# Two of three expert stages gather their rows by an index table; filler products close each norm

## The edit

In D and F the token rows are written once in token order by four plain transfers. DVE marks, for each of the 32 columns of slot numbers, the row and the half tile that it falls in; 32 accumulating PE products of these marks give a table that holds for each slot its token, destination and gate. POOL then gathers each tile by token number (two indirect transfers a tile) inside the tile loop. The per-tile routing steps on DVE go. Stage B keeps its scatter. The two choices of a token are added on DVE, before the turn, and all return transfers are issued without waiting for a buffer. The sum with `plus` moves from ahead of the loop into its tiles 1 to 4. Buffers D and F need no zero fill. Each norm ends with 8 extra products of 512 columns whose result is not read.

```diff
+    FILLING = 8
@@ norm_stage, TensorE
                     mm.then_inc(var_ready, 1)
+                for _ in range(FILLING):
+                    pe.matmul(ps[:, GROUP, :], consts["mean"][:, :], squared[:, 0, 0, :], start=True, stop=True)
@@ latent_attention, SyncE
-            zero_rows(sp, t["scratch_D_in"], zeros, slots_zeroed)
...
-            zero_rows(sp, t["scratch_B_in"], zeros, slots_zeroed)
-            zero_rows(sp, t["scratch_F_in"], zeros, slots_zeroed)
-            sp.wait_ge(slots_zeroed, 16 * len(MOE_CHOICES))
+            zero_rows(sp, cleared, zeros, rows_cleared)
+            sp.wait_ge(rows_cleared, 16)
@@ moe, SyncE
+            if SCATTER:
+                sp.wait_ge(scattered, 16 * KT)
+                for i in range(SLOTS):
+                    load(i)
+            else:
+                for g in range(NBLK):
+                    sp.wait_ge(s["tok_ready"], BT // 2 * (g + 1))
+                    sp.dma_start(rows_dram[g * BLK:(g + 1) * BLK, :].rearrange("(n p) d -> p n d", p=P),
+                                 y_tok[:, g * BT:(g + 1) * BT, :]).then_inc(s["y_stored"], 16)
+                sp.wait_ge(s["y_stored"], 16 * NBLK)
...
             for g in range(NBLK):
-                if g >= GATHERS:
-                    sp.wait_ge(s["back_ps"], g - GATHERS + 1)
                 for k in range(K):
...
+                    sp.dma_start(taken(g, k), from_tokens(g, k)).then_inc(back_loaded[g], 16)
@@ moe, GpSimd
+            def gather(i):
+                if i >= LOADS:
+                    pool.wait_ge(s["turned_ps"], i - LOADS + 1)
+                for h in range(H):
+                    at = i * H + h
+                    pool.indirect_dma_start(out=tile_in[:, i % LOADS, h, :], out_offset=None, in_=rows_dram,
+                                            in_offset=bass.IndirectOffsetOnAxis(ap=token_of[:, at:at + 1], axis=0))\
+                        .then_inc(tile_loaded[i % LOADS], 16)
...
+                pool.wait_ge(s["y_stored"], 16 * NBLK)
+                pool.wait_ge(s["tokens_ready"], 1)
+                for i in range(LOADS):
+                    gather(i)
+                fetch(RAWS - 1)
+                pool.wait_ge(s["dest_ready"], 1)
...
                 fetch(i)
+                if not SCATTER:
+                    gather(i)
                 store(i - RAWS)
@@ moe, TensorE
+            for r in range(KT) if not SCATTER else []:
+                pe.wait_ge(s["marked"], r // RUN + 1)
+                mm = pe.matmul(ps[:, 2, 0:K * HALVES], in_row[:, r, :], in_half[:, r, :, :].rearrange("p k n -> p (k n)"),
+                               start=r == 0, stop=r == KT - 1)
...
-                        for k in range(K):
-                            at = ((g % GATHERS) * K + k) * BT + n
-                            mm = pe.matmul(ps[:, 1 + C * (g % 2) + c, n * P:(n + 1) * P], taken[:, at, c * P:(c + 1) * P],
-                                           consts["ident"][:, :], start=k == 0, stop=k == K - 1)
+                        mm = pe.transpose(ps[:, 1 + C * (g % 2) + c, n * P:(n + 1) * P], taken(g, 0)[:, n, c * P:(c + 1) * P],
+                                          consts["ident"][:, :])
@@ moe, VectorE
+                for n in range(MARK_RUNS):
+                    cells = slice(n * RUN, (n + 1) * RUN)
+                    at_half = [P, RUN, HALVES]
+                    step(dve.tensor_tensor(in_half[:, cells, 0, :], count_c[:, 0:HALVES].unsqueeze(1).broadcast_to(at_half),
+                                           half_of[:, 2, cells].unsqueeze(2).broadcast_to(at_half), ALU.is_equal))
+                    if K == 2:
+                        step(dve.tensor_tensor(in_half[:, cells, 1, :], in_half[:, cells, 0, :],
+                                               gates[:, cells].unsqueeze(2).broadcast_to(at_half), ALU.mult))
+                    step(dve.tensor_tensor(in_half[:, cells, 0, :], in_half[:, cells, 0, :],
+                                           own[:, cells].unsqueeze(2).broadcast_to(at_half), ALU.mult))
+                    dve.tensor_tensor(in_row[:, cells, :], count_c[:, :].unsqueeze(1).broadcast_to([P, RUN, P]),
+                                      row_in[:, cells].unsqueeze(2).broadcast_to([P, RUN, P]), ALU.is_equal).then_inc(s["marked"], 1)
...
             for j in range(PIECES):
                 w_lo(0, j)
+            if not SCATTER:
+                find_rows()
...
+                if 1 <= i <= NBLK:
+                    add_more(i - 1)
...
+            def sum_up(g):
+                dve.wait_ge(back_loaded[g], 16 * K)
+                dve.tensor_tensor(taken(g, 0), taken(g, 0), taken(g, 1), ALU.add).then_inc(s["summed"], 1)
```

More of the change, by code:

```diff
@@ L209, in wait, with latent_attention @@
         engine.wait_ge(semaphore, value)
-def latent_attention(nc, consts, x, a, ctx_n, w_qkv, w_o, t, zeros, slots_zeroed, norm):
+def latent_attention(nc, consts, x, a, ctx_n, w_qkv, w_o, norm, cleared, zeros, rows_cleared):
     HP = 8
@@ L680, in moe @@
     N = E * KT
-    SLOTS, XC = slots_of(K), ROUTE[K]
-    DW = D + XC
-    FIRST_EXPERT, SWAP, OTHER = D, slice(D + 1, D + 3), slice(D + 3, D + 5)
+    SLOTS = slots_of(K)
     MOST = T // SLOT
@@ L696, in moe @@
     H = SLOT // P
-    GATHERS, ZS, LOADS = 2, 3, 3
+    HALVES = SLOTS * H
+    SCATTER = K == 1
+    DW = D + 1 if SCATTER else D
+    ZS, LOADS = 3, len(t["soft_tile_loaded"])
+    MARK_RUNS = 4
+    RUN = KT // MARK_RUNS
+    ROUND = 12582912.0
     BT = BLK // P
@@ L701, in moe @@
     wide = [P, TILES, E]
-    slots_dram, made_dram = t[f"scratch_{name}_in"], t[f"scratch_{name}_out"]
+    rows_dram, made_dram = t[f"scratch_{name}_in"], t[f"scratch_{name}_out"]
     with ExitStack() as stack:
@@ L709, in moe @@
         steps_c, tiles_c, part_c = sc.sb("steps_c", [P, MOST]), sc.sb("tiles_c", [P, SLOTS]), sc.sb("part_c", [P, 1])
[L710 removed]
+        token_c, slot_c, count_c = sc.sb("token_c", [P, TILES]), sc.sb("slot_c", [P, HALVES]), sc.sb("count_c", [P, P])
         small = [(router_w[:, :, :], t[f"{name}_router_w"]), (order[:, :], t["c_order"]), (tri[:, :], t["c_before"]),
[L712 removed]
+                 (token_c[:, :], t["c_token"]), (slot_c[:, :], t["c_slot"][:, 0:HALVES]), (count_c[:, :], t["c_count"]),
                  (steps_c[:, :], t["c_slots"][:, 0:MOST]), (tiles_c[:, :], t["c_tiles"][:, 0:SLOTS]), (part_c[:, :], t["c_part"])]
@@ L725, in moe @@
         norm([(dst, src, small_loaded) for dst, src in small])
[L727 to L738, removed]
-        row_of = sc.sb("row_of", [P, SLOTS], U32)
[L740 to L744, removed]
@@ L745, in moe @@
-        dest_of = sc.sb("dest_of", [P, SLOTS, H], U32)
+        row_of = sc.sb("row_of", [P, SLOTS], U32)
+        dest_of, token_of = sc.sb("dest_of", [P, HALVES], U32), sc.sb("token_of", [P, HALVES], U32)
+        gate_of = sc.sb("gate_of", [P, SLOTS, H, 1])
         y_tok = sc.sb("y_tok", [P, TILES, DW])
+        slot_of = sc.sb("slot_of", [P, KT], U32) if SCATTER else None
         raw = sc.sb("raw", [P, RAWS, ROW])
         w_split = sc.sb("w_split", [P, 2, 2, PIECES * PIECE], F32R)
+        with ExitStack() as routing:
+            rs = Scope(nc, routing, name)
+            logits_t = rs.sb("logits_t", [P, BLK])
+            score, left, index, keep, expd = (rs.sb(n, wide) for n in ("score", "left", "index", "keep", "expd"))
+            hot = rs.sb("hot", [P, E, K, TILES])
+            rowv = rs.sb("rowv", [P, 10, TILES])
+            colv = rs.sb("colv", [P, 5, G])
+            temp = rs.sb("temp", [P, 2])
+            ones_n = rs.sb("ones_n", [P, N])
+            cum, place = rs.sb("cum", [P, N]), rs.sb("place", [P, N])
+            per_e = rs.sb("per_e", [P, 5, E])
+            fits = rs.sb("fits", [P, E, MOST])
+            over = rs.sb("over", [P, SLOTS, E])
+            expert_f, row_f = rs.sb("expert_f", [P, SLOTS]), rs.sb("row_f", [P, SLOTS])
+            slot_f = rs.sb("slot_f", [P, KT])
+            half_of = rs.sb("half_of", [P, 3, KT])
+            row_in, own = rs.sb("row_in", [P, KT]), rs.sb("own", [P, KT])
+            in_row, in_half = (None, None) if SCATTER else (rs.sb("in_row", [P, KT, P]), rs.sb("in_half", [P, KT, K, HALVES]))
+            dest_f, back_f, token_f = (rs.sb(n, [P, HALVES]) for n in ("dest_f", "back_f", "token_f"))
@@ L757, in moe @@
         names = """by_expert_ps by_expert_ready logits_ps dve_step act_asked act_done maxima_ready maxima_all sums_ready sums_all
-                   ones_ready tok_ps tok_ready hot_ready prefix_ps rows_ready slots_ready plus_added
+                   ones_ready tok_ps tok_ready hot_ready prefix_ps rows_ready y_stored slots_ready marked table_ps tokens_ready plus_added
                    turned_ps hi_ready lo_ready w_hi_ready w_lo_ready hidden_ps active_ready product_ready
-                   h_hi_ready h_lo_ready out_ps z_ready chosen swapped routed dest_ready back_ps x_added"""
+                   h_hi_ready h_lo_ready out_ps z_ready dest_ready summed back_ps x_added"""
```

(125 more changed lines are left out.)

4 lines of the change are left out of this document (removed).

## What the kernel has to compute

```python
logits = xf @ gate_w.T
rw, sel = jax.lax.top_k(logits, TOP_K)                      # TOP_K = 2
rw = jax.nn.softmax(rw.astype(jnp.float32), axis=-1)
for e in range(E):                                          # E = 8
    we = jnp.sum(jnp.where(sel == e, rw, 0.0), axis=-1)
    h = jax.nn.silu(xf @ w1[e].T) * (xf @ w3[e].T)
    out = out + h @ w2[e].T * we[:, None]
```

## Where the time went without the edit

| | |
|---|---|
| time of the profiled execution | 3657.57 us |
| its span | 3655.7 us |
| PE busy | 2893.9 us, 79% |
| DVE busy | 2082.4 us, 57% |
| ACT busy | 1506.0 us, 41% |
| POOL busy | 979.5 us, 27% |
| granted PE clock, mean | 0.889 |
| wait of PE for the first tile of B | 31.8 us |
| PE idle between the norm and the router product of D | 7.7 us (8.4 in F, 7.7 in B) |
| last landing wait of PE in the return of D, F, B | 10.8, 10.7, 9.7 us |
| split of stage D's first weights on DVE (3 pieces) | 3.49 us, from 1539.66 |
| zero fill of buffer D issued | at 216.5 us |
| zero fills of buffers B and F issued | at 1065.3 and 1065.9 us |

### One profiled run, no edit

One profiled execution on the slowest core, in us unless ns is written; L12 is line 12 of the kernel. 1 busy time (PEld: TensorE's weight loads), 2 busy tenths in 40 slices (PEclk: granted clock), 3 DMA queues, 4 the chain that ended last, 5 costly groups with the idle time before them and its releaser, 6 DMA issues. The chain is left out here.

```text
span 3655.7 us, 42769 instructions
## 1 busy us (share of the span) xinstructions
PE 2893.9 (79%) x14730; PEld 1697.0 (46%) x14730; DVE 2082.4 (57%) x3914; ACT 1506.0 (41%) x2123; POOL 979.5 (27%) x584
## 2 busy tenths in 40 slices
PE   6999999999995669459878799999729960069989
PEld 3554555545542543159842333333229940034457
DVE  4555555555542335548744688788338838843266
ACT  2444444444443334236524255555516630022254
POOL 1565555655663320133300000000043310001100
PEclk7999999999997789679988699999869985579999
DMA  1020000000032420146410000000036510010060
GB/s 33 5 74 2 4 6 2 4 6 6 0 81 73 140 74 1 52 156 222 151 59 1 12 4 5 1 5 2 2 141 222 208 58 7 1 18 35 23 231 24
DMA packets 87478, 196.48 MB, mean 54 GB/s; under 512 B 20235, under 2 KB 62603, under 8 KB 79384
## 3 DMA queue, kind: packets, MB, share of 16 engines
q0 software_dynamic: 18480, 108.86, 8.3%
q1 hardware_dynamic: 67432, 85.24, 7.8%
q10 hardware_dynamic: 1408, 0.32, 0.0%
HBM read 144.73 MB, written 48.13 MB: 53 GB/s over the span
## 5 line engine op out<-in xcount | busy, mean ns | idle before, releaser
L640 POOL TENSOR_TENSOR A_key_sums<-A_key_sums,A_probs 128x1024 f32<-128x1024 f32 (+1 forms) x224 | 527.0, 2372 | 228.1 <-ACT A_probs L541 228.1
L541 ACT ACTIVATE A_probs<-A_banks 128x512 f32<-128x512 f32 (+1 forms) x576 | 329.6, 597 | 387.4 <-PE A_banks L462 385.1
L590 DVE TENSOR_REDUCE A_part_max<-A_banks 128x1 f32<-128x367 f32 x768 | 354.0, 531 | 156.8 <-PE A_banks L383 155.5
L1869 DVE TENSOR_REDUCE F_part_max<-F_banks 128x1 f32<-128x512 f32 x512 | 325.1, 684 | 59.7 <-PE F_banks L1722 56.9
L1815 ACT ACTIVATE F_probs<-F_banks 128x1024 f32<-128x1024 f32 x256 | 248.4, 1023 | 237.4 <-PE F_banks L1768 237.2
L411 PE MATMUL A_banks<-A_probs,A_v_tok 128*64 128x512 f32 x1152 | 278.7, 605 | 0.0
L460 PE MATMUL A_banks<-A_q_one,A_k_one 128*128 128x512 f32 (+1 forms) x576 | 256.2, 445 | 26.3 <-ACT A_probs L541 23.3
L383 PE MATMUL A_banks<-A_k_one,A_q_one 128*128 128x368 f32 x768 | 230.1, 382 | 6.8 <-ACT A_v_tok L521 6.4
L462 PE MATMUL A_banks<-A_q_two,A_k_two 128*128 128x512 f32 (+1 forms) x576 | 227.6, 395 | 0.0
L822 POOL MEMSET F_ones_n<- 128x256 f32 x1 | 0.3, 312 | 750.5 <-POOLq L108 750.5
L383 PEld LDWEIGHTS A_banks<-A_k_one,A_q_one 128*128 128x128 f32 x768 | 147.3, 192 | 94.6 <-DVE A_part_max L590 58.5
(11 more groups left out here) (593 smaller groups left out, 6233.6 us busy)
## 6 DMA issues: line engine op xcount, KB each, us to landing
Hm_staged<-in_H_w SPq DMA_DIRECT2D x6, 1024.0 KB, 5.8
moe_in_D<-A_zeros SPq DMA_DIRECT2D x1, 6003.0 KB
moe_in_F<-A_zeros SPq DMA_DIRECT2D x1, 6003.0 KB
D_tile_in<-moe_in_D SPq DMA_DIRECT2D x23, 261.0 KB, 5.0
F_tile_in<-moe_in_F SPq DMA_DIRECT2D x23, 261.0 KB, 5.5
H_phi<-in_H_w SPq DMA_DIRECT2D x5, 1024.0 KB, 5.7
H_w<-in_H_w SPq DMA_DIRECT2D x5, 1024.0 KB, 4.9
D_y_tok<-moe_out_D SPq DMA_DIRECT2D x8, 512.0 KB, 5.3
```

The source lines that it names most:

```text
L541: act.activation(probs[0:kw, j, kt % RING, blk * BLK:(blk + 1) * BLK], ps[0:kw, half % 3, :], ACT.Exp, scale=1.0 / 8.0).then_inc(s["exp_re ...
L590: dve.tensor_reduce(part_max[:, i // 3, i % 3:i % 3 + 1], ps[:, MAX_BANKS[i % 3], 0:PIECE], AX.X, ALU.max).then_inc(s["piece_max"], 1)
L640: pool.tensor_tensor(key_sums[0:kw, j, :], before, probs[0:kw, j, kt % RING, :], ALU.add).then_inc(s["summed"], 1)
L1869: op = dve.tensor_reduce(part_max[:, maximum_at(hd, qt), kb:kb + 1], bank, AX.X, ALU.max)
```

## Timing with the edit

The edit saved 2.4% of the run time.

The changed kernel takes 3561.51 us (median of 4 runs, 3557.94 to 3570.43) against 3655.61 us for the kernel before on the same chip (4 runs, 3649.05 to 3659.69). The ratio is 0.9755, 95% interval 0.9739 to 0.9770: 94 us less. The profiled execution is the slowest of the four, 3570.43 us, with a span of 3568.6 us.

A forecast was written before the change was run, and what follows sets the result against it. Stages D and F stand still on POOL issuing indirect transfers, and the tile loop is bound by TensorE. Savings of 64 + 13 + 5 = 82 us; predicted 3577 us, range 3548 to 3610, chance faster 0.94.

The forecast's parts named there:

- The main cause: Fronts of D and F: TensorE starts near 1557 in place of 1589, saving 32 us in each, 64 in all.
- VectorE's marks: New front of D: four rounds of marks, each 2.7 to 3.0 us, 12 us in all.
- its split of the first weights: New front of D: the split, 3.49 us, stands ahead of the table's last steps (1 us).
- two gathers with their landing: End of the new front of D: two gathers take 3 us and their landing 3 us.
- the front: D from slot numbers to TensorE's start: small steps, marks, split, table's last steps, gathers and landing, 24 us.
- The tile loops: Loops bound by TensorE, 201 of 218 us busy; no change beyond a few us at the first tiles.
- its slower case: Gathers queue behind 1.5 MB weight fetches, 46 tiles each wait over 2.5 us: 115 us more, near 3690; chance slower 0.04.
- GpSimd's load: Tile loop: POOL goes from 78 to perhaps 140 of 218 us with two more transfers a tile.
- The return: Half the product records and the buffer waits go: 5 us less in D and in F, 3 in B.
- The fillers: After norms, in TensorE's 7.7 us idle: perhaps 1 us a norm, 5 to 8 us saved, least certain term.
- The zero fills: They lie beside stage A's work; nothing expected there.

## Afterwards

### Why the prediction came true, and which terms were mis-sized

Forecast was 3577 us (3548 to 3610), faster; measured 3561.51, ratio 0.9755. The sum forecast 82 us less; it was 94. (82 off the 3657 us before would be 3575; the forecast was 2 us above its own sum.)

**The main cause was named and sized rightly.** Before the change TensorE stood 62 us in each of stages D and F. From 1535.3 to 1581.1 us GpSimd issued D's 32 scatters and one weight fetch, one after the other, and the last landing and the reading back took until 1589.4. With the table and two gathers the first turn follows the slot numbers after 24.7 us in place of 56.7 in D, 24.6 in place of 56.6 in F: 64 us. With the scatter kept in both, and the fillers and the new return in place, the kernel took 3619.3 us, ratio 0.9921 against 0.9755. That is 61 us of the gain, with 10 us either way, and fits the 64 less the few us that the tile loops lost. It stands for the table and gathers together with what came with them; moving the sum with `plus` (4.63 us of VectorE a stage) into the loop was not tried alone.

**Inside that term two parts were wrong and cancelled.** The forecast had VectorE's marks and its split of the first weights on the path, then 6 us for two gathers with their landing. The marks were sized well (0.54 us for 368 elements, 1.23 for 1,024). But what released the last steps was TensorE, whose table products the forecast had put at nothing: it ran their 64 records from 1520.8 to 1534.8 at a granted clock of 0.50, which is 1.2 GHz, after it had stood idle 10.5 us; VectorE waited 2.06 us for it. The gathers with landing then took 4.1 us from the first issue, not 6. That the front took 24.7 us against a forecast of 24 is in this part luck.

**The tile loops lost a few us, as forecast, and by the mechanism of its slower case, in which gathers queue behind weight fetches.** A gather stood behind the 1.5 MB weight fetch issued just ahead of it. With the gather issued ahead of the fetch the median landing in D fell from 5.9 to 3.2 us, the waits in the later turns went, and the loops of D and F took 2.8 us less each than in the changed kernel. The slower case had over 2.5 us in each of 46 tiles; the loops lost 3.2 us in D and 0.5 in F altogether, as TensorE waited in only 10 and 8 turns. GpSimd's load was put too high: forecast to go from 78 to 140 us busy of 218, it went from 76 to 123 over the whole loop of D, 234 and 237 us.

**The return was mis-sized: forecast 13 us for three stages, measured 19.5, of which some 4 came back in two of the norms behind.** The forecast counted half the product records gone; it was three quarters in D and F (128 to 32), as a transpose is one record and a float32 product with the identity two. With the choices added by TensorE again the returns took 4.1, 4.7 and 3.9 us longer in D, F and B, and the kernel 3570.9 us. So of the 19.5 us some 12.7 came from the cheaper turn and 6.8 from issuing all transfers at once. What the forecast did not see is a price in D and F: before the change the norm behind D starts at full clock (1.00), while behind the new return it starts at 0.66 to 0.80 and takes 1.6 to 2.7 us more (1.7 to 1.9 behind F), in each of the four kernels that have it. Behind B, three of these four kernels start the norm at full clock and lose nothing. The net is about 15 us against the forecast 13, by other steps than the forecast's.

**The fillers were mis-sized most: forecast 5 to 8 us, measured 18, with 9 us either way.** Without them the kernel took 3579.7 us, ratio 0.9805. In D the router product starts 21.7 us after the norm with or without them, so they cost nothing there; before them TensorE was idle for 7.7 us and its 16 router records, which overlap, then took 1061 ns each, behind them 592 ns. In every trace with fillers the slot numbers of B, D and F come 1.7, 1.4 to 2.2 and 1.8 us sooner after the router product, where the forecast had 1 us a norm. That places 5.4 us of the 18. Where the rest lies is open: the other stretches moved by as much between kernels whose code is the same there (stage A took 1088.6 to 1092.1 us in three of them). By the median times the fillers made most of the difference between 82 and 94, but the 9 us of uncertainty is nearly as large as that difference.

**The zero fills show no cost, as forecast:** the stretch of stage A in which D's fill is issued took 195.7 us with it and 195.7 without. Over the stretch of the fill of F, kernels with it took 117.3 and 118.6 us, those without it 115.5 to 118.6.

The Trainium skill ("Perfetto Trace Analysis", "DMA Instruction — SWDGE (GPSIMD)") says that the profiled end of a transfer issued by GpSimd is the end of descriptor generation, not of the data's movement. The trace agrees: a gather's record lasts 0.96 us, its landing came a median of 5.9 us after issue, or 3.2 with no fetch ahead of it. The records' length thus shows what GpSimd can issue, and only the landing shows the queueing.

### What to carry to other kernels

Where an engine issues a long row of small indirect transfers in front of a pipeline, count them times their spacing: 32 scatters and a fetch, 1.28 us apart and four of them 2.25, were 46 of the 62 us that TensorE stood still in each stage. A table of indices built by products lets the first tile go after two transfers and hides the rest in the loop, but there the gathers share a queue with large fetches, and their order decides whether they are late. Where TensorE's own work is cut in a stage that waits for transfers, look at its clock in the stage behind: in D and F that gave back 1.6 to 2.7 us a norm. Single traces differed by several us in stages whose code was the same, so a small gain should be seen in more than one.

### What the runs showed of the hardware that was not expected

The spacing of indirect transfers grew from 1.28 to 2.25 us while VectorE worked on large tiles in SBUF. Timeline of the kernel before, stage D:

```profile
1535.12 4.63 DVE L1066 TENSOR_TENSOR g_x<-g_x,g_y 128x1024 f32<-128x1024 f32 x4
1535.29 1.94 POOL L835 DMA_INDIRECT moe_in_D<-D_y_tok,D_slot_of  x1 [2.93 <-DVE D_slot_of L1061]
...
1539.66 3.49 DVE L1096 TENSOR_TENSOR D_w_split<-D_raw,D_w_split 128x1024 fp32r<-128x1024 f32 x3
1539.78 1.96 POOL L835 DMA_INDIRECT moe_in_D<-D_y_tok,D_slot_of  x1 [0.30 <-issue]
1542.04 1.97 POOL L835 DMA_INDIRECT moe_in_D<-D_y_tok,D_slot_of  x1 [0.30 <-issue]
1544.31 0.97 POOL L835 DMA_INDIRECT moe_in_D<-D_y_tok,D_slot_of  x1 [0.30 <-issue]
```

Four scatters issued while VectorE added and split took 1.93 to 1.97 us, those after it 0.97 to 0.99; in stage F it was the same. In stage B, where a single split of 1.23 us ran beside the scatters, the two next to it took 0.97 and 1.04. The Trainium skill ("SBUF — State Buffer", "SBUF: two separate sides") gives a pair of ports that VectorE and GpSimd share under an exclusive lock; the rows of D and F agree in direction, as the scatter slows from the first such operation to the last, while B's hardly show it. No run here isolated it.

A transpose of a 128x128 float32 block is one record of 418 ns (median, at a clock of 0.57 over the return), the product with the identity two of 275 ns (at 0.77). And in D and F only the longer row of products handed full clock to the norm behind: TensorE, busy 16.4 us of the 30 of D's return where it added the choices, had a clock of 0.77 there and 1.00 in the first 8 us of the norm; busy 7.9 us of 25.9 with the transposes, it had 0.57 and then 0.67.
